# Self attention on one core: maxima on both sides of the values, four scores in a row two steps ahead

## The chip, the cores and the metric

The kernel runs on one core of a Trainium2 chip. The metric is the device time of one execution in microseconds, the lower the better; the profile adds the span of one profiled execution. TensorE multiplies matrices into PSUM, VectorE and ScalarE read PSUM, GpSimd works on SBUF, and SyncE issues most of the DMAs. The engines run on their own and wait for each other at semaphores.

## The reference

A decoder layer on x of 4 x 1024 x 256 in fp32: self attention with rotary embedding, cross attention to 77 context rows, and a quantised feed-forward part with a depthwise convolution, each followed by a layer norm of the sum with its input. Only self attention is changed, 16 heads of 16 dimensions, over the 1024 rows of each of the 4 batches:

```python
q = apply_rotary(q, cos, sin)
k = apply_rotary(k, cos, sin)
attn = jnp.einsum('bhqd,bhkd->bhqk', q, k) * scale
attn = jax.nn.softmax(attn, axis=-1)
out = jnp.einsum('bhqk,bhkd->bhqd', attn, v)
```

## The kernel before, in words

The program is a row of stages. `attention_inputs` makes queries, keys and values, each fp32 number of a query or key split into three bf16 parts; `self_attention`, the stage in question, makes the attention; two more stages do the rest.

`self_attention` works on groups of 4 heads (`HG`), so 4 groups (`NG`) in each of 4 batches (`NB`), 16 in all. The first three batches are a loop that the chip runs (`Fori`), the last is written out. A group is 16 steps: 2 halves of 512 queries (`HALF`), and in each half 8 tiles of 128 keys. `every_group` calls each engine's `body(b, gl, last)`.

In a step the kernel does four things, for two groups at once:

- Scores (`form_scores`, L513): for each head one bf16 matmul with the 128 keys on the rows and the 512 queries on the columns, into one bank of PSUM. Its 112 rows hold the parts of the operands, and two rows with the negated maximum of each query, so that the scores come out with the maximum taken off. `scores` is a ring of 3 banks; unit w of a group uses bank (64 gl + w) % 3, and waits until the exponential has read that bank.
- Exponentials (`exponential`, L635), on ScalarE: one for each head and step, 512 columns, into `probs`, which has 2 steps.
- Values (`values`, L527): the probabilities times the values, in fp32, which the trace shows as 8 matmuls a step; the four heads use four column groups of 32 of the array (`tile_position`) and gather in one bank, `acc`, over the 8 tiles of a half. A column of ones in the values gives the sum of the probabilities. ScalarE copies `acc` to SBUF after each half (`copy_sums`, L643).
- Maxima of the following group: TensorE forms its scores once more with the queries on the rows, 48 rows only (`max_pair`, L501). Two heads at a time go to different halves of the array's rows (`main_rows`), into two neighbouring banks. VectorE takes the maximum of both in one reduction over 128 x 1024 (`take_max`, L577). `for_max` has 2 x 2 banks. There are 32 such pairs in a group, 2 a step.

After steps 8 and 16 VectorE combines the maxima of a half (`combine`, L582), splits them in two bf16 parts and transposes them (`turn_rows`, L589 to L596); SyncE then writes them into the two rows of the queries (`store_max_rows`, L427). The following group's scores need them.

The order on TensorE is written out by hand. A step is: score 2, values of the step, a pair, scores 3 and 0, a pair, score 1, where scores 0 and 1 belong to the next step. On ScalarE it is four exponentials in the order of the heads, and in steps 8 and 16 the copy stands behind the second of them. VectorE takes the step's two maxima, then does the combining. SyncE's queue holds, for each group, the maximum rows of half 1, the load of the next values, 24 loads of queries and keys of a later group (`load_qk`, L77 and L79), the sums of half 0, the maximum rows of the next group's half 0, and the sums of half 1. PSUM has eight banks: 3 for `scores`, 4 for `for_max`, 1 for `acc`.

Of the kernel before, what the change touches and what calls it, by code (L numbers as in the profile page):

```python
# [6 lines left out]
ACT = mybir.ActivationFunctionType  # L7
# [4 lines left out]
P = 128  # L12
# [6 lines left out]
HG = 4  # L19
# [313 lines left out]
def self_attention(nc, t, u):  # L333
# [6 lines left out]
    with ExitStack() as ctx:  # L340
# [47 lines left out]

        UNITS = 64
        BATCH = NG * UNITS  # L390
        PAIRS = 32
        MAX_ROWS_LOAD = 16 * 4

        def after(b, gl, n=1):

            return b + (gl + n) // NG, (gl + n) % NG

        def unit_before(b, w):

            return BATCH * b + (w - 2 if w >= 3 else (0, -2, -1)[w])  # L400

# [3 lines left out]
        def _(sp):  # L405
# [10 lines left out]
            def load_v(b, gl, first):  # L416
                if not first:

                    sp.wait_ge(pv_done, 16 * (NG * b + gl - 1) + 2)
                sp.dma_start(v[gl % 2][:], t["values"][b, gl].rearrange("k p x -> p k x")).then_inc(v_in[gl % 2], 16)  # L420
# [68 lines left out]
        def _(pe):  # L489

            def max_pair(b, gl, n):

                half, pair, tile, keys = n // 16, n // 8 % 2, n // 2 % 4, n % 2
                if n == 0:
                    pe.wait_ge(qk_in[gl], QK_LOAD * (b + 1))

                pe.wait_ge(max_taken, PAIRS * (NG * b + gl - 1) + n + 1)
                for odd in range(2):
                    h = 2 * pair + odd
                    rows = main_rows(h)  # L500
# [4 lines left out]
            def form_scores(b, gl, w):  # L505

                half, tile, h = w // 32, w // 4 % 8, w % 4
                if w % 32 == 0:

                    pe.wait_ge(max_in[half], MAX_ROWS_LOAD * (NG * b + gl + 1) + 1)  # L510

                pe.wait_ge(exp_done, unit_before(b, UNITS * gl + w) + 3)
                nc.tensor.matmul(scores[:, (UNITS * gl + w) % 3], k[gl][0:KT_ROWS, h, tile * P:(tile + 1) * P],  # L513
                                 q[gl][0:KT_ROWS, half, h], start=True, stop=True).then_inc(scores_done, 1)

            def values(b, gl, step):
# [7 lines left out]

                pe.wait_ge(exp_done, UNITS * g + 4 * step + 4 + 3)
                for h in range(HG):
                    mm = nc.tensor.matmul(acc[VW * h:VW * (h + 1)], v[gl % 2][:, tile, h],  # L527
                                          probs[:, step % 2, h], start=(tile == 0), stop=(tile == 7),
                                          tile_position=(0, VW * h))
                mm.then_inc(pv_done, 1)  # L530

            def body(b, gl, last):
                following = after(b, gl)

                def score(step, h):
                    w = 4 * step + h
                    if w < UNITS:
                        form_scores(b, gl, w)
                    elif not last:
                        form_scores(*following, w - UNITS)  # L540
# [12 lines left out]
            for w in range(6):  # L553
                form_scores(0, 0, w)
            every_group(pe, body)
# [12 lines left out]
        def _(dve):  # L568

            dve.sem_inc(max_taken, 2)  # L570

            def take_max(b, gl, n):

                half, pair, tile, keys = n // 16, n // 8 % 2, n // 2 % 4, n % 2
                dve.wait_ge(max_scores, PAIRS * (NG * b + gl - 1) + n + 1)
                first = 8 * pair + tile
                nc.vector.tensor_reduce(halves[:, half, first:first + 5:4, keys], for_max[:, n % 2], AX.X,  # L577
                                        ALU.max).then_inc(max_taken, 1)

            def combine(b, gl, half):  # L580
                dve.wait_ge(max_taken, PAIRS * (NG * b + gl - 1) + 16 * (half + 1) + 2)
# [16 lines left out]
            def body(b, gl, last):  # L598
                following = after(b, gl)
                for step in range(1, 17):  # L600
                    if not last:
                        take_max(*following, 2 * step - 2)
                        take_max(*following, 2 * step - 1)
                    if isinstance(b, int) and gl == 1 and step == 1:
# [19 lines left out]
        def _(act):  # L624
            act.sem_inc(exp_done, 3)
            act.sem_inc(acc_free, 1)
            act.sem_inc(pv_done, 2)

            def exponential(b, gl, w):
                step, h = w // 4, w % 4  # L630
                act.wait_ge(scores_done, BATCH * b + UNITS * gl + w + 1 + 1)
                if h == 0:

                    act.wait_ge(pv_done, 16 * (NG * b + gl) + step + 1)
                nc.scalar.activation(probs[:, step % 2, h], scores[:, (UNITS * gl + w) % 3], ACT.Exp,  # L635
                                     scale=float(D) ** -0.5).then_inc(exp_done, 1)

            def copy_sums(b, gl, half):
                g = NG * b + gl

                act.wait_ge(pv_done, 16 * g + 8 * (half + 1) + 2)
                act.wait_ge(sums_out[half], 128 * g + 1)
                nc.scalar.copy(sums[:, half], acc[:]).then_inc(acc_free, 1)  # L643

            def body(b, gl, last):
                following = after(b, gl)
                for step in range(1, 17):
                    for h in range(HG):
                        if step < 16:
                            exponential(b, gl, 4 * step + h)  # L650
                        elif not last:
                            exponential(*following, h)
                        if h == 1 and step in (8, 16):
                            copy_sums(b, gl, step // 16)

            for w in range(4):
                exponential(0, 0, w)
            every_group(act, body)


# [925 lines left out]
```

## Time and profile before

| | us |
|---|---|
| median of 3 runs | 1764.04 |
| lowest and highest | 1760.83 and 1765.93 |
| the profiled execution, its own time | 1772.46 |
| its span in the profile | 1770.5 |
| self attention's share of that span, first score to last copy | 299 to 1048 |

In the rows below a time is in us from the start of the span. PE is TensorE, PEld its weight loads, DVE is VectorE, ACT is ScalarE, SPq the DMAs that SyncE issues. An entry in brackets is the time the engine idled before the row, and what the profile holds to have ended it; neighbouring instructions of one line are merged, with their count behind the x.

### The profile page before, as it was taken

Reading aid. Unit: us, or ns where it says so; the run is one execution under the profiler, and the core shown is the slowest. Engines: PE = TensorE matmul, PEld = TensorE weight load, DVE = VectorE, ACT = ScalarE, POOL = GpSimd, SP = SyncE. Lnnn points to the kernel's source line nnn. Section 1 sums busy time; section 2 is a strip of 40 time slices with the busy share of each in tenths; the row PEclk is TensorE's granted clock in tenths of the full one; section 3 lists DMA queues with packets and bytes.
Section 4 is the critical chain, followed back from the end, with each engine's and each line's share of the span. In section 5 each row is a group of like instructions: output and inputs, shape, how many; then the busy total and the mean of one; then the engine's idle time right before and its main releaser. Section 6 shows DMA issues by size and latency. Waiting matters only on the chain. (4 is left out here: it accounts for less than half of the span.)

```text
span 1770.5 us, 23598 instructions
## 1 busy us (share of the span) xinstructions
PE 1430.0 (81%) x6826; PEld 637.2 (36%) x6826; DVE 1306.5 (74%) x1775; ACT 911.8 (51%) x1472; POOL 433.7 (24%) x360
## 2 busy tenths in 40 slices
PE   5977575899989998999999977887767876877523
PEld 4844220122212221222222224665545555545402
DVE  3346587688878886888888725769877986887666
ACT  1223211577767775777777751237613751573170
POOL 2032211000000000000000003426473547446355
PEclk9988765899999998999999998999888988988756
DMA  7446732322222221122220122040004001100000
GB/s 228 203 160 232 222 135 63 100 58 55 56 57 53 56 55 49 39 57 55 56 80 13 45 88 73 0 130 1 1 29 126 0 0 38 44 1 0 16 8 24
DMA packets 98330, 119.80 MB, mean 68 GB/s; under 512 B 17120, under 2 KB 75424, under 8 KB 96160
## 3 DMA queue, kind: packets, MB, share of 16 engines
q1 hardware_dynamic: 95648, 109.95, 20.7%
q10 hardware_dynamic: 2560, 8.39, 1.2%
q8 instruction: 57, 0.93, 0.2%
q14 instruction: 65, 0.53, 0.1%
HBM read 69.46 MB, written 40.17 MB: 62 GB/s over the span
## 5 line engine op out<-in xcount | busy, mean ns | idle before, releaser
L577 DVE TENSOR_REDUCE halves<-self_for_max 128x2 f32<-128x1024 f32 x480 | 565.8, 1220 | 111.4 <-PE self_for_max L501 110.7
L635 ACT ACTIVATE self_probs<-self_scores 128x512 f32<-128x512 f32 x1024 | 530.7, 605 | 213.9 <-PE self_scores L513 209.8
L527 PE MATMUL self_acc<-self_probs,self_v 128*32 128x512 f32 x2048 | 281.8, 615 | 2.4 <-issue 1.4
L513 PE MATMUL self_scores<-self_q,self_k 112*128 112x512 bf16 x768 | 238.4, 386 | 8.7 <-ACT self_probs L635 4.0
L1068 PE MATMUL tok_y_ps<-tok_vo,tok_pT 128*128 128x256 f32 x640 | 163.4, 416 | 32.0 <-DVE tok_rp L1342 30.1
L501 PE MATMUL self_for_max<-self_k,self_q 48*128 48x512 bf16 x768 | 151.9, 392 | 15.3 <-DMA self_k<-parts 11.7
L563 POOL TENSOR_TENSOR x<-x,proj_b 128x2048 f32<-128x2048 f32 x1 | 4.5, 4523 | 630.4 <-DMA x<-in_x 630.4
L1068 PEld LDWEIGHTS tok_y_ps<-tok_vo,tok_pT 128*128 128x128 f32 x640 | 133.7, 212 | 64.7 <-DVE tok_rp L1342 27.3
L1025 PE MATMUL tok_s_ps<-tok_qk,tok_rT 128*128 128x462 f32 (+1 forms) x384 | 142.6, 522 | 5.4 <-DVE tok_e L1366 3.3
L501 PEld LDWEIGHTS self_for_max<-self_k,self_q 48*128 48x128 bf16 x768 | 37.0, 93 | 264.7 <-issue 239.6
L1054 PE MATMUL tok_t_ps<-ident,tok_e 128*128 128x128 f32 x320 | 56.4, 318 | 85.6 <-POOL tok_e L1270 57.4
L1184 ACT COPY tok_pT<-tok_t_ps 128x512 f32<-128x512 f32 (+1 forms) x96 | 46.4, 514 | 149.9 <-PE tok_t_ps L1054 148.7
L513 PEld LDWEIGHTS self_scores<-self_q,self_k 112*128 112x128 bf16 x768 | 58.8, 97 | 137.9 <-ACT self_probs L635 76.8
L1276 POOL TENSOR_TENSOR tok_cv<-tok_side,tok_cv 128x1024 f32<-128x1024 f32 x32 | 79.6, 2488 | 93.0 <-ACT tok_side L1195 92.7
L513 PE MATMUL self_scores<-q,k 112*128 112x512 bf16 x256 | 84.2, 407 | 17.7 <-ACT self_probs L635 9.0
L1025 PEld LDWEIGHTS tok_s_ps<-tok_qk,tok_rT 128*128 128x128 f32 x384 | 74.0, 195 | 67.0 <-issue 59.4
L1270 POOL TENSOR_TENSOR tok_e<-tok_e,tok_csum 128x1232 f32<-128x1232 f32 x32 | 78.4, 2451 | 64.3 <-DVE tok_csum L1376 64.3
L1304 POOL TENSOR_TENSOR tok_g<-tok_g,tok_rows 128x2048 f32<-128x2048 f32 x16 | 74.3, 4668 | 16.6 <-ACT tok_rows L1210 16.6
L1054 PEld LDWEIGHTS tok_t_ps<-ident,tok_e 128*128 128x128 f32 x320 | 40.4, 159 | 104.4 <-issue 42.2
L1191 ACT ACTIVATE tok_cv<-tok_hs,conv_b,tok_taps_dq 128x1024 f32<-128x1024 f32 x32 | 39.5, 1235 | 53.7 <-DVE tok_hs L1410 53.4
L279 POOL TENSOR_TENSOR qkv_by_cos<-qkv_plain,x 128x1024 f32<-128x1024 f32 x16 | 42.3, 2643 | 97.8 <-ACT qkv_plain L241 97.8
L527 PEld LDWEIGHTS self_acc<-self_probs,self_v 128*32 128x32 f32 x2048 | 41.0, 109 | 67.8 <-issue 60.5
(149 smaller groups left out, 1919.4 us busy)
## 6 DMA issues: line engine op xcount, KB each, us to landing
parts<-qkv_part SPq DMA_DIRECT2D x48, 256.0 KB, 2.5
self_q<-parts SPq DMA_DIRECT2D x144, 64.0 KB, 2.7
self_k<-parts SPq DMA_DIRECT2D x144, 64.0 KB, 2.4
qkv_swapped<-qkv_plain ACTq DMA_DIRECT2D x32, 256.0 KB, 2.4
values<-qkv_v_ext SPq DMA_DIRECT2D x32, 256.0 KB, 2.7
self_v<-values SPq DMA_DIRECT2D x16, 512.0 KB, 4.6
cross_vo<-cm_vo_out SPq DMA_DIRECT2D x4, 1280.0 KB, 4.5
tok_vo<-cross_vo SPq DMA_DIRECT2D x4, 1280.0 KB, 8.5
```

The costliest lines, as they stand in the source:

```text
L501: mm = nc.tensor.matmul(for_max[:, n % 2, odd], q[gl][rows, half, h, tile * P:(tile + 1) * P], k[gl][rows, h, keys * HALF:(keys + 1) * HAL ...
L513: nc.tensor.matmul(scores[:, (UNITS * gl + w) % 3], k[gl][0:KT_ROWS, h, tile * P:(tile + 1) * P], q[gl][0:KT_ROWS, half, h], start=True, s ...
L527: mm = nc.tensor.matmul(acc[VW * h:VW * (h + 1)], v[gl % 2][:, tile, h], probs[:, step % 2, h], start=(tile == 0), stop=(tile == 7), tile_ ...
L577: nc.vector.tensor_reduce(halves[:, half, first:first + 5:4, keys], for_max[:, n % 2], AX.X, ALU.max).then_inc(max_taken, 1)
L635: nc.scalar.activation(probs[:, step % 2, h], scores[:, (UNITS * gl + w) % 3], ACT.Exp, scale=float(D) ** -0.5).then_inc(exp_done, 1)
L1025: mm = nc.tensor.matmul(s_ps[:, j, 0:n], rT[:, c, k * P:(k + 1) * P], qk[:, c, BH * S * j:BH * S * j + n], start=(c == 0), stop=(c == CC - 1))
L1054: mm = nc.tensor.transpose(t_ps[:, chunk % 2, j % 4 * P:(j % 4 + 1) * P], e[:, k % 2, j * P:(j + 1) * P], ident[:])
L1068: mm = nc.tensor.matmul(y_ps[:], pT[:, k % 2, j], vo[:, j], start=(j == 0), stop=(j == JT - 1))
L1184: nc.scalar.copy(pT[:, k % 2, 4 * chunk:4 * chunk + n].rearrange("p j n -> p (j n)"), t_ps[:, chunk % 2, 0:n * P]).then_inc(s["pT_taken"], 1)
L1270: nc.gpsimd.tensor_tensor(heads, heads, csum[:, k % 2].unsqueeze(2).to_broadcast([P, H, S]), ALU.mult).then_inc(s["pn_done"], 1)
L1276: nc.gpsimd.tensor_tensor(cv[:, m % 2], side[:], cv[:, m % 2], ALU.add).then_inc(s["c2_done"], 1)
L1304: nc.gpsimd.tensor_tensor(g[part], g[part], rows[:, part[2]].unsqueeze(1).to_broadcast([P, FT // 2, HALF]), ALU.mult).then_inc(s["u_done"], 1)
```

## The change

TensorE's step becomes: a pair, the values, a pair, then the four scores of the step after the next in a row. Scores are formed two steps ahead of the values and not one and a half. `scores` gets 4 banks as 2 pairs; the exponential takes two heads at a time (128 x 1024), and a pair of scores waits until the exponential of its own pair, one step before, is done. `probs` gets 4 steps. `for_max` becomes a ring of 3 single banks; each matmul for a maximum counts up by itself, VectorE makes 4 reductions of 128 x 512 a step, and a pair waits until all earlier maxima but the last are taken (at the start of a batch, where the ring starts anew, all of them). The copy of the sums moves ahead of the step's exponentials.

```diff
-        probs = sb("probs", [P, 2, HG, HALF], F32)
+        probs = sb("probs", [P, 4, HG, HALF], F32)
...
-        scores = ps("scores", [P, 3, HALF])
-        for_max = ps("for_max", [P, 2, 2, HALF])
+        scores = ps("scores", [P, 2, 2, HALF])
+        for_max = ps("for_max", [P, 3, HALF])
...
-                pe.wait_ge(max_taken, PAIRS * (NG * b + gl - 1) + n + 1)
+                first = 1 if (gl, n) == (0, 0) else 0
+                pe.wait_ge(max_taken, MAXIMA * (NG * b + gl - 1) + 2 * n - 1 + first + 2)
                 for odd in range(2):
                     h = 2 * pair + odd
                     rows = main_rows(h)
-                    mm = nc.tensor.matmul(for_max[:, n % 2, odd], q[gl][rows, half, h, tile * P:(tile + 1) * P],
+                    mm = nc.tensor.matmul(for_max[:, (MAXIMA * gl + 2 * n + odd) % 3],
+                                          q[gl][rows, half, h, tile * P:(tile + 1) * P],
                                           k[gl][rows, h, keys * HALF:(keys + 1) * HALF], start=True, stop=True)
-                mm.then_inc(max_scores, 1)
+                    mm.then_inc(max_scores, 1)
...
+                for pair in range(2):
+
+                    pe.wait_ge(exp_done, UNITS * (NG * b + gl) + 2 * step + pair - 1 + 2)
+                    for odd in range(2):
+                        h = 2 * pair + odd
+                        mm = nc.tensor.matmul(scores[:, pair, odd], k[gl][0:KT_ROWS, h, tile * P:(tile + 1) * P],
+                                              q[gl][0:KT_ROWS, half, h], start=True, stop=True)
+                    mm.then_inc(scores_done, 1)
...
                 for step in range(1, 17):
-                    score(step, 2)
+                    if not last:
+                        max_pair(*following, 2 * step - 2)
                     values(b, gl, step - 1)
                     if not last:
-                        max_pair(*following, 2 * step - 2)
-                    score(step, 3)
-                    score(step + 1, 0)
-                    if not last:
                         max_pair(*following, 2 * step - 1)
-                    score(step + 1, 1)
-
-            for w in range(6):
-                form_scores(0, 0, w)
+                    if step < 15:
+                        form_scores(b, gl, step + 1)
+                    elif not last:
+                        form_scores(*following, step - 15)
+
+            for step in range(2):
+                form_scores(0, 0, step)
...
-                nc.vector.tensor_reduce(halves[:, half, first:first + 5:4, keys], for_max[:, n % 2], AX.X,
+                at = 8 * pair + 4 * odd + tile
+                dve.wait_ge(max_scores, MAXIMA * (NG * b + gl - 1) + m + 1)
+                nc.vector.tensor_reduce(halves[:, half, at, keys:keys + 1], for_max[:, (MAXIMA * gl + m) % 3], AX.X,
                                         ALU.max).then_inc(max_taken, 1)
...
-                nc.scalar.activation(probs[:, step % 2, h], scores[:, (UNITS * gl + w) % 3], ACT.Exp,
+                nc.scalar.activation(probs[:, step % 4, 2 * pair:2 * pair + 2], scores[:, pair], ACT.Exp,
                                      scale=float(D) ** -0.5).then_inc(exp_done, 1)
...
                 for step in range(1, 17):
-                    for h in range(HG):
-                        if step < 16:
-                            exponential(b, gl, 4 * step + h)
+                    if step in (8, 16):
+                        copy_sums(b, gl, step // 16)
+                    for pair in range(2):
+                        if step < 15:
+                            exponential(b, gl, step + 1, pair)
                         elif not last:
-                            exponential(*following, h)
-                        if h == 1 and step in (8, 16):
-                            copy_sums(b, gl, step // 16)
+                            exponential(*following, step - 15, pair)
```

The counts of the semaphores in `load_v`, `values`, `combine` and `copy_sums` follow suit.

## Rows read from the trace of the kernel before

**Rows 1.** The page, part 5: costliest groups of self attention, busy us, mean ns, idle before.
```profile
L577 DVE TENSOR_REDUCE halves<-self_for_max 128x2 f32<-128x1024 f32 x480 | 565.8, 1220 | 111.4 <-PE self_for_max L501 110.7
L635 ACT ACTIVATE self_probs<-self_scores 128x512 f32<-128x512 f32 x1024 | 530.7, 605 | 213.9 <-PE self_scores L513 209.8
...
L513 PE MATMUL self_scores<-self_q,self_k 112*128 112x512 bf16 x768 | 238.4, 386 | 8.7 <-ACT self_probs L635 4.0
L501 PE MATMUL self_for_max<-self_k,self_q 48*128 48x512 bf16 x768 | 151.9, 392 | 15.3 <-DMA self_k<-parts 11.7
```

**Rows 2.** Table of stretches, an ordinary group of batch 1, from values to values.
```profile
594.30:638.60 44.30, 43.97 (x261) 10.47 (x262) 39.00 (x41) 33.99 (x68) 0.00 (x0) 1.00 0.22 55
```

The columns are the stretch, its length, the busy time of TensorE, its weight loads, VectorE, ScalarE and GpSimd with instructions, the granted clock, the share of the DMA engines and GB/s.

**Rows 3.** Timeline, a plain step: start us, us, instruction, idle before in brackets.
```profile
603.72 0.61 PE L513 MATMUL self_scores<-self_q,self_k 112*128 112x512 bf16 x2
...
604.15 2.06 ACT L635 ACTIVATE self_probs<-self_scores 128x512 f32<-128x512 f32 x4 [0.66 <-PE self_scores L513]
...
604.26 0.39 PE L501 MATMUL self_for_max<-self_k,self_q 48*128 48x512 bf16 x2
...
604.58 0.61 PE L513 MATMUL self_scores<-self_q,self_k 112*128 112x512 bf16 x2
...
605.12 1.07 PE L527 MATMUL self_acc<-self_probs,self_v 128*32 128x512 f32 x8
...
606.12 0.39 PE L501 MATMUL self_for_max<-self_k,self_q 48*128 48x512 bf16 x2
...
606.44 0.39 PE L513 MATMUL self_scores<-self_q,self_k 112*128 112x512 bf16 x1
606.55 1.23 DVE L577 TENSOR_REDUCE halves<-self_for_max 128x2 f32<-128x1024 f32 x1 [0.36 <-PE self_for_max L501]
```

**Rows 4.** Timeline, step 8 of the same group, with the copy and the combining.
```profile
613.28 1.06 PE L527 MATMUL self_acc<-self_probs,self_v 128*32 128x512 f32 x8
...
614.49 0.58 ACT L643 COPY self_sums<-self_acc 128x512 f32<-128x512 f32 x1 [0.61 <-PE self_acc L527]
...
614.71 2.36 DVE L577 TENSOR_REDUCE halves<-self_for_max 128x2 f32<-128x1024 f32 x2 [0.36 <-PE self_for_max L501]
614.98 2.56 ACT L635 ACTIVATE self_probs<-self_scores 128x512 f32<-128x512 f32 x5
...
615.63 0.10 PEld L513 LDWEIGHTS self_scores<-self_q,self_k 112*128 112x128 bf16 x1 [0.40 <-ACT self_probs L635]
...
616.44 1.07 PE L527 MATMUL self_acc<-self_probs,self_v 128*32 128x512 f32 x8
...
617.98 2.34 DVE L577 TENSOR_REDUCE halves<-self_for_max 128x2 f32<-128x1024 f32 x2
```

**Rows 5.** Timeline of VectorE in the stage before: two reductions of 512.
```profile
270.06 1.28 DVE L320 TENSOR_REDUCE halves<-qkv_for_max 128x1 f32<-128x512 f32 x2
```

**Rows 6.** Timeline of ScalarE in the stage before: two operations of 1024.
```profile
112.01 1.06 ACT L256 ACTIVATE qkv_part<-qkv_rest 128x1024 bf16<-128x1024 f32 x1 [1.26 <-issue]
112.98 1.04 ACT L252 ACTIVATE qkv_part<-qkv_by_cos 128x1024 bf16<-128x1024 f32 x1
```

**Rows 7.** Timeline at the end of batch 0, around the jump of the loop.
```profile
493.45 0.39 PE L513 MATMUL self_scores<-q,k 112*128 112x512 bf16 x1 [0.69 <-ACT self_probs L635]
...
500.73 0.54 PE L513 MATMUL self_scores<-q,k 112*128 112x512 bf16 x1 [3.44 <-ACT self_probs L635]
...
503.95 1.07 PE L527 MATMUL self_acc<-self_probs,self_v 128*32 128x512 f32 x3 [0.83 <-issue]
```

**Rows 8.** Timeline of the last group, which has no maxima to form.
```profile
1040.78 2.06 ACT L635 ACTIVATE self_probs<-self_scores 128x512 f32<-128x512 f32 x4 [0.33 <-PE self_scores L513]
...
1041.43 0.39 PE L513 MATMUL self_scores<-self_q,self_k 112*128 112x512 bf16 x1 [0.26 <-ACT self_probs L635]
...
1043.17 1.08 ACT L635 ACTIVATE self_probs<-self_scores 128x512 f32<-128x512 f32 x2 [0.33 <-PE self_scores L513]
```

**Rows 9.** Timeline of group 0, step 15: the next group's first score.
```profile
359.66 0.39 PE L513 MATMUL self_scores<-self_q,self_k 112*128 112x512 bf16 x1 [0.93 <-DMA self_q<-self_max_rows_t]
```

More of the change, by code:

```diff
@@ L387, in every_group @@
                 body(NB - 1, gl, gl == NG - 1)
-        UNITS = 64
-        BATCH = NG * UNITS
-        PAIRS = 32
+        UNITS = 32
+        MAXIMA = 64
         MAX_ROWS_LOAD = 16 * 4
@@ L500, in max_pair, with form_scores @@
                     rows = main_rows(h)
-                    mm = nc.tensor.matmul(for_max[:, n % 2, odd], q[gl][rows, half, h, tile * P:(tile + 1) * P],
+                    mm = nc.tensor.matmul(for_max[:, (MAXIMA * gl + 2 * n + odd) % 3],
+                                          q[gl][rows, half, h, tile * P:(tile + 1) * P],
                                           k[gl][rows, h, keys * HALF:(keys + 1) * HALF], start=True, stop=True)
-                mm.then_inc(max_scores, 1)
-            def form_scores(b, gl, w):
-                half, tile, h = w // 32, w // 4 % 8, w % 4
-                if w % 32 == 0:
+                    mm.then_inc(max_scores, 1)
+            def form_scores(b, gl, step):
+                half, tile = step // 8, step % 8
+                if step % 8 == 0:
                     pe.wait_ge(max_in[half], MAX_ROWS_LOAD * (NG * b + gl + 1) + 1)
-                pe.wait_ge(exp_done, unit_before(b, UNITS * gl + w) + 3)
-                nc.tensor.matmul(scores[:, (UNITS * gl + w) % 3], k[gl][0:KT_ROWS, h, tile * P:(tile + 1) * P],
-                                 q[gl][0:KT_ROWS, half, h], start=True, stop=True).then_inc(scores_done, 1)
+                for pair in range(2):
[5 more added lines that the diff above has]
+                    mm.then_inc(scores_done, 1)
             def values(b, gl, step):
@@ L601, in body @@
                     if not last:
-                        take_max(*following, 2 * step - 2)
-                        take_max(*following, 2 * step - 1)
+                        for m in range(4 * step - 4, 4 * step):
+                            take_max(*following, m)
                     if isinstance(b, int) and gl == 1 and step == 1:
@@ L624, in _, with exponential @@
         def _(act):
-            act.sem_inc(exp_done, 3)
+            act.sem_inc(exp_done, 2)
             act.sem_inc(acc_free, 1)
[L627 to L632, printed above, removed]
+            act.sem_inc(pv_done, 4)
+            def exponential(b, gl, step, pair):
+                act.wait_ge(scores_done, UNITS * (NG * b + gl) + 2 * step + pair + 1 + 1)
+                if pair == 0:
                     act.wait_ge(pv_done, 16 * (NG * b + gl) + step + 1)
-                nc.scalar.activation(probs[:, step % 2, h], scores[:, (UNITS * gl + w) % 3], ACT.Exp,
+                nc.scalar.activation(probs[:, step % 4, 2 * pair:2 * pair + 2], scores[:, pair], ACT.Exp,
                                      scale=float(D) ** -0.5).then_inc(exp_done, 1)
@@ L639, in copy_sums @@
                 g = NG * b + gl
-                act.wait_ge(pv_done, 16 * g + 8 * (half + 1) + 2)
+                act.wait_ge(pv_done, 16 * g + 8 * (half + 1) + 4)
                 act.wait_ge(sums_out[half], 128 * g + 1)
@@ L647, in body @@
                 for step in range(1, 17):
-                    for h in range(HG):
-                        if step < 16:
-                            exponential(b, gl, 4 * step + h)
-                        elif not last:
-                            exponential(*following, h)
-                        if h == 1 and step in (8, 16):
-                            copy_sums(b, gl, step // 16)
-            for w in range(4):
-                exponential(0, 0, w)
+                    if step in (8, 16):
[3 more added lines that the diff above has]
+                            exponential(b, gl, step + 1, pair)
+                        elif not last:
+                            exponential(*following, step - 15, pair)
+            for step in range(2):
+                for pair in range(2):
+                    exponential(0, 0, step, pair)
             every_group(act, body)
```

21 lines of the change are left out of this document (6 added, 15 removed).

## The prediction

> **What bounds the kernel now.** I read the page first: the costliest groups of the self attention stage [rows 1]. They say what work there is, not what sets the pace: VectorE takes maxima for 565.8 us, ScalarE exponentials for 530.7 us, and TensorE has its matmuls for scores and maxima beside those for values. The table of stretches settles it for one ordinary group of four heads: of 44.30 us (values to values) TensorE is busy 43.97, VectorE 39.00, ScalarE 33.99, at full granted clock [rows 2]. So TensorE is the bound, and the question is what its 2.72 us per step consist of.
>
> The timeline of a plain step shows that [rows 3]. From start to start: two scores 0.54 (603.72 to 604.26), a pair for maxima 0.32, two scores 0.54, values 1.00 (605.12 to 606.12), a pair 0.32; together 2.72, which is also 606.44 - 603.72. TensorE waits for nobody here. Two scores in a row are busy 0.61 and one 0.39, so the second starts 0.22 after the first; but the work after the second starts 0.32 after it. A pair, whose two matmuls run side by side on different rows of the array, also takes 0.32. So the last matmul before another kind of work holds the array 0.10 longer than one that is followed by its own kind. A step has five such changes.
>
> Next the steps that are longer. In steps 8 and 16 the copy of the sums sits between exponentials: it starts at 614.49, the exponentials behind it are late, and a score waits 0.40 for one, then another [rows 4]. From values at 613.28 to values at 616.44 is 3.16, that is 0.44 over a plain step. Over the group the two such steps are 44.30 - 16 x 2.72 = 0.78 over; as the ends of that stretch are read to 0.1, I take 0.80 a group. At the end of a batch a score waits 0.69 more because the ring of three score banks starts anew (256 is no multiple of 3), and behind the loop's jump TensorE idles 3.44 and 0.83 [rows 7].
>
> **The change, part by part.**
> *Order on TensorE.* New: pair 0.32, values 1.00, pair 0.32, four scores 3 x 0.22 + 0.32 = 0.98; together 2.62. Four changes of kind where there were five, 0.10 less per step. No row shows a pair followed by values. Bounds: 0.22, if nothing is paid (step 2.52), and 0.42, if it costs double (step 2.72, no gain). I take 0.32, since pair to scores, scores to pair and scores to values all cost the same 0.10 in the rows, whichever two the change is between. In 15 groups that form maxima, 16 steps each: 240 x 0.10 = -24.0 us (0 to -48).
>
> *Maxima.* Two reductions of 1024 become four of 512. Two of 512 back to back took 1.28 in the previous stage [rows 5], one takes 0.69, so they start 0.59 apart; I use 0.60. A step is 2.40 of VectorE against 2.62 of TensorE: still no bound on average. But the ring shrinks from four banks to three, and a pair may now start only when all but the last earlier maximum is taken. Put pair A at 0. A reduction starts 0.43 after its pair (606.12 to 606.55 in [rows 3]) and frees its bank 0.69 + 0.05 later; the 0.05 is what lies between an exponential's end (1040.78 + 0.60) and the score that waits for it (1041.43) in [rows 8]. A0 starts at 0.43, A1 at 1.03; the bank that pair B needs is free at 1.17, and TensorE arrives at 1.32. B0 starts at 1.75, B1 at 2.35; free at 2.49, and the next pair A comes at 2.62. No wait, with 0.13 to spare.
>
> *The work behind the maxima.* After step 8 and 16 VectorE reduces, casts, subtracts and transposes before the next maximum: the last reduction ends at 614.71 + 2.36 = 617.07 and the next starts at 617.98, 0.91 later [rows 4]. Before, two whole pairs of banks and 0.36 of idle time per step cover that. Now: B1 ends at 3.04, the next A0 starts at 3.95 and frees its bank at 4.69, while the pair B behind it is wanted at 2.62 + 1.32 = 3.94. TensorE stands 0.75 in the next step; queued behind are the four scores, then ScalarE. One step on, all is caught up (the next B0 starts at 5.17 and frees at 5.91, pair A is wanted at 6.00). 30 halves, two of them beside the jump's fetch stall: 28 x 0.75 = +21.0 us. Bounds: 0, if something I miss covers it, and 1.0, if it adds in full with the lost start-up.
>
> *Exponentials.* Two of 1024 for four of 512. Four took 2.06, so 0.485 apart, 1.94 a step. None of 1024 is in the stage; in the previous stage two ScalarE copies of 1024 start 0.97 apart and take 1.04 to 1.06 [rows 6]. Two are 1.94 again: no gain, no loss. The chain score, both exponentials, score of the next step but one: 0.66 (0.22, then 604.15 - 603.72 in [rows 3]) + 0.97 + 1.1 + 0.05 = 2.78 to the second half, and 2.16 more for TensorE's order back to the first: 4.94 for two steps, 2.47 each, under 2.62. So ScalarE stays covered.
>
> *The copy ahead of the exponentials.* With scores two steps ahead, the step's second exponential starts 0.3 after its values do (a score pair started 1.31 ahead of them, plus 0.65 and 0.97), so the copy starts at 1.3 and the next exponential can at 1.3 + 0.49 = 1.8 (614.49 to 614.98 in [rows 4]). The first new pair of scores is ready at 1.97. Nothing waits. That takes back 0.80 in each of 15 groups: -12.0 us. Next in line to be late is the combining above, already counted.
>
> *Ring reset at the end of a batch.* Scores have two fixed pairs of banks now: -0.8 x 3 = -2.4 us. The reset moves to the maxima, at a point where VectorE is behind anyway (counted).
>
> *Last group, without maxima.* Exponentials set the pace (a score waits 0.26 for one), 1043.17 - 1040.78 = 2.39 a step, since each score waits for its single bank [rows 8]. New: 2.78 + 1.53 for two steps, 2.16 each; with its copy step about -4.0 us.
>
> *Losses.* The first maxima wait 11.7 us for keys [rows 1]; the first values now stand behind that wait, and two more scores ahead of it: +1.0. In group 0 the scores of the next group already wait 0.93 for their maximum rows, whose time is set by SP's queue of loads, which is not shortened [rows 9]; what group 0 gains by then is waited for: +1.2. One reciprocal on VectorE in the last batch finds a shallower ring: +0.5. SP's other waits keep their slack; its transfers are the same in number and order.
>
> *Sum:* -24.0 - 12.0 + 21.0 - 2.4 - 4.0 + 1.0 + 1.2 + 0.5 = -18.7 us. Against the profiled execution (span 1770.5 and 2 us around it, time 1772.46) that is 1753.8; this execution was 8.4 above the median of the runs, 1764.04, from which the forecast is 1745.
>
> **A page's figure.** Two 512-wide reductions start 0.59 apart in [rows 5]. The Trainium skill, "VectorE: DVE Perf Modes", section on the TRN2 errata, gives a VectorE operation out of PSUM 120 cycles plus one per element at 0.96 GHz; estimated from that page, a reduction of 512 is 0.66 us, four are 2.63, and VectorE would be the bound by a hair. The trace disagrees with that page by 0.07 us. What such a spacing would do is the second case below.
>
> **The rivals.**
> 1. *As worked out*, 1745, own range 1737 to 1753. Chance 0.57.
> 2. *VectorE becomes the bound, mildly.* Reductions spaced 0.66: a half is 32 x 0.66 + 0.91 = 22.03 against the 8 x 2.62 + 0.75 = 21.71 of the forecast; 0.32 x 30 = 9.6 more, 1754.6. For it: in [rows 5] the pair was an isolated one, and waits between VectorE and TensorE now come twice as often. That it would be so by the Trainium skill is the paragraph above. Chance 0.13.
> 3. *VectorE becomes the bound, fully (slower).* If reductions do not overlap and take their 0.69 each: 22.08 + 0.91 = 22.99 a half, 1.28 x 30 = 38 more, 1783. It decides against the change from a spacing of 0.67 on (22.35 a half). Against it: the 1.28 for two, and 2.36 for two of 1024 whose own time is 1.22 each. Chance 0.09, and 0.02 for a loop jump whose fetch falls worse.
> 4. *The change of kind is not saved.* A pair ahead of values costs 0.42: 24 more, 1769, within 0.3% of no change. Chance 0.11.
> 5. *More is saved:* the stall behind the combining is covered, 21 less, 1724. Nothing in the rows covers it; a pair that pays nothing ahead of values (24 less) would come to much the same. Chance 0.08.
>
> **How the numbers follow.** A difference under 0.3% (5.3 us) can't be told from none. Faster by more (under 1758.7): cases 1, 2, 5, 0.78. Same: case 4, 0.11. Slower: case 3, 0.11. The range 1733 to 1760 holds cases 1 and 2 with their edges and the upper part of 5 and the lower part of 4; left out are 3, most of 4 and of 5.
>
> **What the profile after would show.** A plain step of 2.62 from values to values; a pair followed by values 0.32 later; four scores with starts 0.22 apart; VectorE reductions of 512 in twos 0.60 apart with idle of about 0.1 before each two; steps 9 and 1 longer by 0.75 with a pair waiting for VectorE; no wait at the copies; a last group of 2.16 a step; an ordinary group of 43.4 instead of 44.3. The forecast is wrong if VectorE shows no idle time between plain steps, if a pair ahead of values takes 0.42, or if the granted clock falls behind the new stalls of 0.75, which are longer than the 0.40 and 0.69 after which it stayed full in these rows.

## The result, and the profile after

| | median, us | ratio to before, 95% interval |
|---|---|---|
| before | 1764.57 | |
| after | 1746.45 | 0.989 (0.9865 to 0.9915) |

The change makes the kernel 1.1% faster, 18.1 us by the medians; 1745 was forecast. The profiled execution has a span of 1748.0 us against 1770.5, 22.5 less, and nearly all of that lies in self attention: from the first pair for maxima to the last values it ran from 316.5 to 1046.7 before, 730.2 us, and runs from 316.4 to 1024.3 after, 707.9. This length, 22.3 us shorter, is used below to compare executions, because the start of the stage moves by up to 8 us from one execution to the next.

The page's costliest groups of the stage, after; the columns are those of [rows 1]:

```profile
L572 DVE TENSOR_REDUCE halves<-self_for_max 128x1 f32<-128x512 f32 x960 | 614.7, 685 | 44.8 <-PE self_for_max L497 38.0
L629 ACT ACTIVATE self_probs<-self_scores 128x1024 f32<-128x1024 f32 x512 | 496.1, 1021 | 243.5 <-PE self_scores L513 243.4
...
L513 PE MATMUL self_scores<-self_q,self_k 112*128 112x512 bf16 x768 | 201.8, 384 | 3.8 <-DMA self_q<-self_max_rows_t 3.2
...
L497 PE MATMUL self_for_max<-self_k,self_q 48*128 48x512 bf16 x768 | 151.9, 392 | 36.7 <-DVE halves L572 15.9
```

VectorE works 49 us longer than in [rows 1], and TensorE is faster all the same. TensorE's idle time ahead of pairs is 36.7 where it was 15.3, and the releaser named first is VectorE, no longer the load of keys. An ordinary group in the table of stretches, the one that answers to [rows 2]:

```profile
544.60:587.70 43.10, 41.88 (x258) 10.54 (x256) 42.28 (x73) 31.96 (x35) 0.00 (x0) 1.00 0.24 57
```

43.10 us instead of 44.30 (43.4 was forecast). VectorE is busy for 42.28 of them, TensorE for 41.88: at this resolution one can't see any more which of them sets the pace. The granted clock is 1.00, with a stall behind both halves in the stretch. The timeline shows which engine waits. A plain step, to be laid beside [rows 3]:

```profile
603.68 0.39 PE L497 MATMUL self_for_max<-self_k,self_q 48*128 48x512 bf16 x2
...
604.00 1.06 PE L528 MATMUL self_acc<-self_probs,self_v 128*32 128x512 f32 x8
...
605.00 0.39 PE L497 MATMUL self_for_max<-self_k,self_q 48*128 48x512 bf16 x2
...
605.32 1.04 PE L513 MATMUL self_scores<-self_q,self_k 112*128 112x512 bf16 x4
606.04 1.94 ACT L629 ACTIVATE self_probs<-self_scores 128x1024 f32<-128x1024 f32 x2 [0.67 <-PE self_scores L513]
...
606.29 0.39 PE L497 MATMUL self_for_max<-self_k,self_q 48*128 48x512 bf16 x2
```

Pair to values 0.32, values to pair 1.00, pair to scores 0.32, four scores 0.97: 2.61 a step, and no bracket on a TensorE matmul. The combining in step 8, and the step behind it, to be laid beside [rows 4]:

```profile
608.03 1.29 DVE L572 TENSOR_REDUCE halves<-self_for_max 128x1 f32<-128x512 f32 x2
...
609.22 1.06 PE L528 MATMUL self_acc<-self_probs,self_v 128*32 128x512 f32 x8
609.36 0.19 DVE L577 TENSOR_REDUCE neg_max<-halves 128x16 f32<-128x32 f32 x1
...
610.09 0.21 DVE L591 STREAM_TRANSPOSE self_max_rows_t<-self_parts_max 128x32 bf16<-128x32 bf16 x1
610.23 5.74 DVE L572 TENSOR_REDUCE halves<-self_for_max 128x1 f32<-128x512 f32 x9
...
610.96 0.39 PE L497 MATMUL self_for_max<-self_k,self_q 48*128 48x512 bf16 x2 [0.67 <-DVE halves L572]
...
612.57 1.06 PE L528 MATMUL self_acc<-self_probs,self_v 128*32 128x512 f32 x8
```

The last reduction ends at 609.32 and the next starts at 610.23, 0.91 later. The pair behind the values waits for it at 610.96, and the step, values to values, is 612.57 - 609.22 = 3.35, 0.74 over a plain one. Nothing waits at the copy any more (ScalarE's copy of this group starts at 607.87 and the exponentials behind it at 608.65). At the end of group 0 the rows of the maxima are late, to be laid beside [rows 9]:

```profile
355.62 2.69 SPq L422 DMA_DIRECT2D self_q<-self_max_rows_t  x4
...
359.51 1.03 PE L513 MATMUL self_scores<-self_q,self_k 112*128 112x512 bf16 x4 [2.57 <-DMA self_q<-self_max_rows_t]
...
360.79 1.93 PE L528 MATMUL self_acc<-self_probs,self_v 128*32 128x512 f32 x8
```

The wait is 2.57 us where it was 0.93, and behind it values take 1.93 instead of 1.06: TensorE had been idle and its granted clock was down from 2.4 to 1.2 GHz (0.81 on average from 356 to 365).

### The profile page after: what moved, and what is told of

It reads as the page before. It is cut to its first block and busy times, and to the rows that moved or that the text cites. A ratio compares the mean times of both kernels' runs of the same rounds, so it can differ in the third digit from the quotient of the medians.

```text
span 1748.0 us, 23007 instructions
## 1 busy us (share of the span) xinstructions
PE 1393.0 (80%) x6813; PEld 639.0 (37%) x6826; DVE 1355.5 (78%) x2255; ACT 877.2 (50%) x960; POOL 434.1 (25%) x360
## 5 line engine op out<-in xcount | busy, mean ns | idle before, releaser
L572 DVE TENSOR_REDUCE halves<-self_for_max 128x1 f32<-128x512 f32 x960 | 614.7, 685 | 44.8 <-PE self_for_max L497 38.0
L629 ACT ACTIVATE self_probs<-self_scores 128x1024 f32<-128x1024 f32 x512 | 496.1, 1021 | 243.5 <-PE self_scores L513 243.4
L528 PE MATMUL self_acc<-self_probs,self_v 128*32 128x512 f32 x2048 | 277.9, 615 | 6.5 <-issue 5.9
L513 PE MATMUL self_scores<-self_q,self_k 112*128 112x512 bf16 x768 | 201.8, 384 | 3.8 <-DMA self_q<-self_max_rows_t 3.2
L497 PE MATMUL self_for_max<-self_k,self_q 48*128 48x512 bf16 x768 | 151.9, 392 | 36.7 <-DVE halves L572 15.9
L513 PE MATMUL self_scores<-q,k 112*128 112x512 bf16 x256 | 69.9, 397 | 8.0 <-DMA q<-self_max_rows_t 7.7
```

What stands on the lines that cost most here:

```text
L497: mm = nc.tensor.matmul(for_max[:, (MAXIMA * gl + 2 * n + odd) % 3], q[gl][rows, half, h, tile * P:(tile + 1) * P], k[gl][rows, h, keys * ...
L513: mm = nc.tensor.matmul(scores[:, pair, odd], k[gl][0:KT_ROWS, h, tile * P:(tile + 1) * P], q[gl][0:KT_ROWS, half, h], start=True, stop=True)
L572: nc.vector.tensor_reduce(halves[:, half, at, keys:keys + 1], for_max[:, (MAXIMA * gl + m) % 3], AX.X, ALU.max).then_inc(max_taken, 1)
L629: nc.scalar.activation(probs[:, step % 4, 2 * pair:2 * pair + 2], scores[:, pair], ACT.Exp, scale=float(D) ** -0.5).then_inc(exp_done, 1)
```

## The experiments

Each kernel was timed in rounds with the kernel before on the same chip, and profiled once. "Stage" is the length defined above. The medians of the kernel before in those rounds were 1764.57 us beside the changed kernel, 1768.61 beside the next four and 1766.59 beside the last four; each ratio is to its own, so kernels of different rounds are compared by the ratio or by the stage.

| kernel | median, us | ratio to before, 95% interval | stage, us |
|---|---|---|---|
| before | 1764.57 | 1 | 730.2 |
| after | 1746.45 | 0.989 (0.9865 to 0.9915) | 707.9 |
| spread_combine | 1727.18 | 0.9753 (0.9718 to 0.9788) | 693.7 |
| rows_first | 1744.49 | 0.9864 (0.983 to 0.9898) | 704.0 |
| copy_between | 1759.40 | 0.9948 (0.9928 to 0.9967) | 720.7 |
| dve_extra | 1744.67 | 0.9869 (0.9829 to 0.9909) | 707.6 |
| dve_fifth | 1768.36 | 1.0004 (0.9982 to 1.0025) | 735.3 |
| five_changes | 1782.11 | 1.0086 (1.0053 to 1.0119) | 749.4 |
| exp512 | 1742.29 | 0.9859 (0.9824 to 0.9894) | 704.7 |
| best_recip | 1719.55 | 0.9725 (0.9699 to 0.9752) | 679.9 |

**The small work of VectorE, taken apart** (spread_combine). `turn_rows` is split in three, with its waits, and called between the reductions:

```diff
+                    whose, half = ((b, gl), 1) if step < 9 else (following, 0)
+                    if step < 9 or not last:
+                        late = {(0, 1): high_part, (0, 3): low_part, (1, 1): turn}
+                    else:
+                        late = {}
+                    for i in range(4):
+                        if not last:
+                            take_max(*following, 4 * step - 4 + i)
+                        if ((step - 1) % 8, i) in late:
+                            late[(step - 1) % 8, i](*whose, half)
...
                     if step in (8, 16):
                         combine(*following, step // 16)
-                        turn_rows(*following, step // 16)
```

> The changed kernel, with VectorE's four small operations behind the maxima of a half no longer in a row: the combining stays at the end of step 8 or 16, the cast comes after the second maximum of the next step, the subtraction after its fourth, the transpose after the second maximum of the step after that. Nothing is left out. Theory (the three-bank ring lets the 0.91 us of small work reach TensorE): of the 0.62 to 0.74 us that the steps after a combining are too long, at most 0.25 are left; some 28 halves, so 10 to 17 us less than the changed kernel, near 1732 us. Rival (those long steps come from something else at the turn of a half, the copy of the sums for one): steps 1 and 9 stay at 3.2 to 3.35 us and the time stays within 2 us of 1746.

The stage is 14.2 us shorter than after, although the late rows of group 0 cost more here (its steps 15 and 16 are 5.6 us over plain ones, 4.2 after). The same place in its timeline:

```profile
606.85 0.19 DVE L578 TENSOR_REDUCE neg_max<-halves 128x16 f32<-128x32 f32 x1
606.95 1.28 DVE L573 TENSOR_REDUCE halves<-self_for_max 128x1 f32<-128x512 f32 x2
...
608.15 0.17 DVE L584 CAST self_parts_max<-neg_max 128x16 bf16<-128x16 f32 x1
608.22 1.28 DVE L573 TENSOR_REDUCE halves<-self_for_max 128x1 f32<-128x512 f32 x2
...
609.32 1.06 PE L528 MATMUL self_acc<-self_probs,self_v 128*32 128x512 f32 x8
609.42 0.17 DVE L589 TENSOR_TENSOR self_parts_max<-neg_max,self_parts_max 128x16 bf16<-128x16 f32 x1
609.50 1.28 DVE L573 TENSOR_REDUCE halves<-self_for_max 128x1 f32<-128x512 f32 x2
```

The next reduction starts 0.07 to 0.10 behind each small operation, where the four in a row held it up by 0.91, and the stretch of an ordinary group is sixteen plain steps:

```profile
544.10:585.80 41.70, 41.70 (x258) 10.49 (x256) 41.25 (x73) 31.89 (x35) 0.00 (x0) 1.00 0.23 59
```

TensorE is busy for all 41.70 us. So the stall behind the combining came from the small work standing in one place: the operations are the same. In a row they start 0.20 to 0.31 apart, each needing the result of the one ahead; one by one they cost 0.07 to 0.10 each, which the 0.21 us that VectorE has to spare in a step covers. How much of the gain is the smaller cost and how much the spare time, this run does not separate. What the three-bank ring still costs is its reset: the step before a batch's last group stays at 3.09, 0.48 over a plain one, three times.

**SyncE's order** (rows_first).

```diff
-                store_sums(b, gl, 0)
                 if not last:
                     store_max_rows(*after(b, gl), 0)
+                store_sums(b, gl, 0)
                 store_sums(b, gl, 1)
```

> The changed kernel, with the store of the next group's maximum rows of half 0 put ahead of the store of the sums of half 0 in SyncE's queue. Theory (group 0's scores wait 2.57 us because the rows stand behind eight stores of sums that took 4.1 us to issue): that wait goes, and the half clock after it with it, together about 4 us in group 0 and nothing elsewhere. Rival (the rows are late because of the 24 loads ahead of both): the wait stays at 2 us or more. The total is expected 3 to 4 us lower, about 1742.

```profile
349.15 2.71 SPq L422 DMA_DIRECT2D self_q<-self_max_rows_t  x4
...
352.08 0.37 SPq L430 DMA_DIRECT2D attn<-self_sums  x1
...
355.23 1.04 PE L513 MATMUL self_scores<-self_q,self_k 112*128 112x512 bf16 x4
```

The rows go out at 349.15, right behind the last load (348.46); in the changed kernel eight stores of sums, from 351.52 to 355.5, stood between the last load (350.80) and the rows. The score behind them waits for nothing: steps 15 and 16 of group 0 are plain ones, where they were 4.2 us longer. The stage is 3.9 us shorter. By the medians alone the 4 us could not be told, and one trace is weak evidence for the amount: in executions with the queue's old order the same two steps are 1.3 (exp512), 3.7 (dve_extra) and 5.6 us (spread_combine) over plain ones, and 0.1 in five_changes, whose longer steps leave the rows more time. That the wait is gone with the new order shows here and in best_recip.

**The copy back between the exponentials** (copy_between).

```diff
                 for step in range(1, 17):
-                    if step in (8, 16):
-                        copy_sums(b, gl, step // 16)
                     for pair in range(2):
...
+                        if pair == 0 and step in (8, 16):
+                            copy_sums(b, gl, step // 16)
```

> The changed kernel, with the copy of the sums back between the two exponentials of its step. Theory: the copy then starts only 2.89 us after the values of its step and the next values, which need the bank, wait 0.92 us; as the combining's stall falls into the same step and is hidden behind it, the net is 0.2 to 0.3 us per half in 30 halves and about 0.9 in each half of the last group: 7 to 9 us more, near 1754. Rival A (the copy's place costs nothing once scores are two steps ahead): no change. Rival B (both stalls add): 0.92 x 32 = 29 us more.

```profile
613.20 1.02 ACT L629 ACTIVATE self_probs<-self_scores 128x1024 f32<-128x1024 f32 x1 [0.67 <-PE self_scores L513]
...
614.12 0.58 ACT L637 COPY self_sums<-self_acc 128x512 f32<-128x512 f32 x1
...
614.75 1.06 PE L528 MATMUL self_acc<-self_probs,self_v 128*32 128x512 f32 x8 [0.91 <-ACT self_sums L637]
...
615.75 0.39 PE L497 MATMUL self_for_max<-self_k,self_q 48*128 48x512 bf16 x2
```

The values wait 0.91, the pair behind them no longer waits: two stalls in one step, of which the longer counts. An ordinary group is 43.7 instead of 43.1, 0.3 us a half, the stage 12.8 longer, somewhat more than the 7 to 9 expected (group 0, the group with the reciprocal and the last group grew by 1.1 to 2.7 each). So the copy's place still matters with scores two steps ahead. Whether the copy ahead of the exponentials would have been enough with scores one and a half steps ahead was not tried.

**How near VectorE is to the bound** (dve_extra, dve_fifth). First a memset of one column after every maximum, 960 in all:

```diff
                                         ALU.max).then_inc(max_taken, 1)
+                nc.vector.memset(idle[:, m:m + 1], 0.0)
```

> The changed kernel with 960 tiny memsets (one column) on VectorE, one after each maximum; their output is not used. It measures how near VectorE is to being the bound. By the prediction's working a step is the larger of TensorE's 2.61 us and four times the spacing of the reductions, 0.60, so 0.21 us a step are free. If a memset takes 0.06 us or more from start to start, four of them use that up: at 0.06 a step is 2.64, at 0.10 it is 2.80 (45 us more over 240 steps), and VectorE shows no idle time in plain steps. Rival (small operations disappear beside the reductions, or VectorE has more room than worked out): the step stays at 2.61 us and the time at 1746.

```profile
602.54 0.69 DVE L573 TENSOR_REDUCE halves<-self_for_max 128x1 f32<-128x512 f32 x1
...
603.18 0.06 DVE L575 MEMSET self_idle<- 128x1 f32 x1
603.22 1.30 DVE L573 TENSOR_REDUCE halves<-self_for_max 128x1 f32<-128x512 f32 x2
```

VectorE did not become the bound: plain steps stay at 2.61 and the stage at 707.6. The memsets are there, 0.06 us each, but they begin before the reduction ahead of them has ended (603.18 against 603.23) and hold up the one behind them by about 0.01. A start-to-start spacing can't be found by adding the duration of a small operation, and this run could not show how near the bound is. Then one real reduction more a step:

```diff
                             take_max(*following, m)
+                            if m % 4 == 1:
+                                nc.vector.tensor_reduce(more_max[:, step - 1:step], more[:], AX.X, ALU.max)
```

> The changed kernel with one more reduction on VectorE in each step of the 15 groups that form maxima, over 256 columns of SBUF, after the second maximum; its output is not used. One-column memsets had vanished beside the reductions, so this one is large enough to count: a reduction of 512 starts the next 0.60 later, of 1024 1.14 later, so 256 columns should hold VectorE 0.33. Theory (a step is the larger of TensorE's 2.61 and VectorE's sum): 2.40 + 0.33 = 2.73 to 2.75 a step, 30 us more over 240 steps, and VectorE without idle time. Rival (TensorE stays the bound, the small ring does not matter): 2.61 and 1746. Rival (the three-bank ring adds its own wait, since the reduction stands between the two pairs): up to 2.61 + 0.33 = 2.94 a step, 79 us more.

```profile
611.30 0.39 PE L500 MATMUL self_for_max<-self_k,self_q 48*128 48x512 bf16 x2
...
612.96 0.41 DVE L603 TENSOR_REDUCE self_more_max<-self_more 128x1 f32<-128x256 f32 x1
613.28 2.47 DVE L575 TENSOR_REDUCE halves<-self_for_max 128x1 f32<-128x512 f32 x4
...
614.02 0.39 PE L500 MATMUL self_for_max<-self_k,self_q 48*128 48x512 bf16 x2
```

The next reduction starts 0.32 later, VectorE has next to no idle time left (busy for 45.36 of the 45.80 us from 594.60 to 640.40), and a plain step is 2.72 (614.02 - 611.30). That is 2.40 + 0.32: a step is the longer of TensorE's 2.61 and VectorE's sum, and in plain steps the ring adds nothing of its own. The stage is 27.4 us longer, against the 30 expected, and the kernel is back at the time of before. So the change worked with 0.21 us of VectorE to spare a step, and 0.32 more would have taken back all of it.

**A fifth change of kind** (five_changes). The same matmuls, in the order pair, values, one score, pair, three scores:

```diff
+                    def form(heads):
+                        if step < 15:
+                            form_scores(b, gl, step + 1, heads)
+                        elif not last:
+                            form_scores(*following, step - 15, heads)
+
                     if not last:
                         max_pair(*following, 2 * step - 2)
                     values(b, gl, step - 1)
+                    form((0,))
                     if not last:
                         max_pair(*following, 2 * step - 1)
-                    if step < 15:
-                        form_scores(b, gl, step + 1)
-                    elif not last:
-                        form_scores(*following, step - 15)
+                    form((1, 2, 3))
```

> The changed kernel with TensorE's step written as pair, values, one score, pair, three scores: the same matmuls with five changes of kind where the changed kernel has four. Theory: the change of kind alone makes a step 2.71, and because the second pair is then issued at 1.64 and the next first pair needs the bank that VectorE frees 1.17 later, the ring makes it 2.81, with a wait of about 0.1 for VectorE ahead of the first pair of a step. So 48 us more than the changed kernel over 240 steps, 1794, slower than the kernel before. Rival (a change of kind costs nothing, the 0.10 saved came from elsewhere): the second pair is issued at 1.54, the step is 2.71 by the ring alone. Rival (neither matters): 2.61.

```profile
609.73 0.39 PE L497 MATMUL self_for_max<-self_k,self_q 48*128 48x512 bf16 x2
...
611.05 0.39 PE L512 MATMUL self_scores<-self_q,self_k 112*128 112x512 bf16 x1
...
611.37 0.39 PE L497 MATMUL self_for_max<-self_k,self_q 48*128 48x512 bf16 x2
...
612.54 0.10 PEld L497 LDWEIGHTS self_for_max<-self_k,self_q 48*128 48x128 bf16 x2 [0.52 <-DVE halves L576]
612.54 0.39 PE L497 MATMUL self_for_max<-self_k,self_q 48*128 48x512 bf16 x2
```

The second pair comes 1.64 behind the first, the single score holding the array 0.32 between its two neighbours, and the next first pair 1.17 behind that: 2.81 a step, both halves of the expectation. The stage is 41.5 us longer (48 were expected; the longer step hides part of the stall behind the combining, which in a half is now 0.56 and 0.35). This order would have made the kernel slower than before, and it shows the other side of the small ring: the pairs must be at least 1.17 apart both ways, and of the two orders tried only pair, values, pair gives that without a wait.

**The form of the exponential** (exp512).

```diff
-                nc.scalar.activation(probs[:, step % 4, 2 * pair:2 * pair + 2], scores[:, pair], ACT.Exp,
-                                     scale=float(D) ** -0.5).then_inc(exp_done, 1)
+                for odd in range(2):
+                    e = nc.scalar.activation(probs[:, step % 4, 2 * pair + odd], scores[:, pair, odd], ACT.Exp,
+                                             scale=float(D) ** -0.5)
+                e.then_inc(exp_done, 1)
```

> The changed kernel with four exponentials of 512 columns a step for two of 1024, waits and buffers as they are. The prediction said that the form is worth nothing (1.94 us a step either way). In the trace after, two of 1024 took 1.94 with 1.02 each, so start 0.92 apart, 1.84 a step, and four of 512 at 0.485 would be 1.94: 0.10 more of ScalarE, all of it beside TensorE in plain steps. Theory: steps stay at 2.61, the last group, which ScalarE does set, gets about 0.05 to 0.1 us a step longer, 1 to 2 us in all, so within 0.2% of 1746. Rival (the wide form is part of the gain): over 1750.

Plain steps stay at 2.61. The last group grows from 31.7 to 32.5 us. The stage as a whole is 3.2 shorter than after, in places that the edit does not touch and that differ from one execution to the next: group 0, whose rows landed earlier (46.4 us from its first values to the next group's, against 48.0), the groups on both sides of the two loop jumps (2.2 together) and the group with the reciprocal (0.8). Beyond the 0.8 us of the last group the wide form is no part of the gain.

**The three together** (best_recip): the spread, SyncE's order, and the reciprocal in six pieces.

```diff
+                        if isinstance(b, int) and gl == 1 and 4 <= step < 10 and i == 1:
+                            now = slice(64 * (step - 4), 64 * (step - 3))
+                            dve.wait_ge(den_in, 16 * (NB - 1))
+                            flat = all_sums[:].rearrange("p b n -> p (b n)")
+                            nc.vector.reciprocal(flat[:, now], flat[:, now]).then_inc(inverted, 1)
```

> The changed kernel with three edits together: VectorE's small operations behind the maxima spread over the next steps, the maximum rows stored ahead of the sums, and the one reciprocal of 384 columns of the last batch in six pieces of 64, one in each of steps 4 to 9 of its group. Nothing is left out. Measured apart, the first left no long step at the turn of a half (13.8 us less span than the changed kernel), and the second took 3.9 us off group 0. The reciprocal now costs 8.17 + 3.47 - 2 x 2.61 = 6.4 us in group 13; in pieces of 0.45 us against 0.21 us free a step it should cost 6 x 0.25 = 1.5. If the three add: 1746 - 17 - 4 - 5 = 1720 us, range 1714 to 1727. Rival (what is won at one place is waited for at the next, a loop jump or a load): no better than the spread alone, 1727.

1719.55 us, 2.7% under before. The stage is 28.0 us shorter than after: 14.2 for the spread; 5.7 for SyncE's order, which is worth more behind the spread (group 0 takes 43.3 us instead of 49.0); 5.0 for the reciprocal, whose group takes 43.1 us instead of the 48.2 with the spread alone; and 3.1 are left, which lie around the loop jumps, whose length differs from one execution to the next.

The group with the reciprocal, first in the changed kernel and then here:

```profile
900.30:949.50 49.20, 44.41 (x261) 10.74 (x259) 44.67 (x74) 31.94 (x35) 4.53 (x1) 0.93 0.20 54
...
878.50:921.60 43.10, 42.20 (x261) 10.50 (x259) 42.80 (x79) 32.05 (x35) 4.53 (x1) 1.00 0.22 61
```

In group 13 the granted clock is now 1.00; with the reciprocal in one piece it was 0.93 in the changed kernel: TensorE stood idle for 3.69 us behind it, up to 908.25, and was at 1.2 GHz from 907 to 914.

## Why the prediction was right, point by point

- *The order on TensorE.* 2.62 a step forecast, 2.61 measured. The price of a pair ahead of values, which no row before showed, is 0.32 as taken. The gain is 0.11 x 240 = 26 us against the 24 of the sum. Pairs and values take what they took; what shrank is the scores, from 2 x 0.54 to 0.97. Rival 4 did not come about, nor did the free pair of rival 5. That changes of kind are what is saved is what five_changes supports: a score that stands alone holds the array for 0.32. The prediction counted 0.10 for the change behind a pair too; the rows show only that a pair holds the array for 0.32, not that 0.10 of it is the change. The sum does not need it.
- *Maxima.* Reductions start 0.60 or 0.61 apart where none waits (two in 1.29, one 0.685 on average), and VectorE is not the bound: rivals 2 and 3 did not come about. dve_fifth shows the mechanism of these rivals to be real, at 2.72 a step. The 0.66 us that were estimated from the Trainium skill ("VectorE: DVE Perf Modes", section on the TRN2 errata) for a reduction of 512 are over the spacing in both traces, and the measurement decides.
- *The stall behind the combining.* 0.75 a half forecast. Measured over a plain step: 0.74 behind step 8 (0.62 in the last batch), 0.62 behind step 16, where the small work takes 0.80 and not the 0.91 that the sum took from step 8 of one group. It stands in 27 halves and not 28, since no pair follows the last combining. By the steps of the trace it comes to some 18.6 us in all, against 21.0. The granted clock did not fall behind these stalls. Rival 5, that they would be covered, is out; spread_combine shows them to be this work's, by removing both.
- *The copy and the score ring's reset.* All the extra time of the steps with a copy is gone (11.8 us, 12.0 forecast), and the 0.86 at each batch's end (2.6 us, 2.4 forecast). copy_between shows that the copy's place is needed for this. The reset of the ring for maxima costs 0.48 in the step before a batch's last group and takes 0.41 off the step behind it; both are counted in the 18.6. So it comes to 0.07 each, close to the nothing that the prediction gave it; without the stall to hide in, in spread_combine, the 0.48 stands alone.
- *Exponentials.* "No gain, no loss" holds where TensorE sets the pace. The spacing of two of 1024 is 0.92, not 0.97, which makes the last group's steps 2.20 and 1.97 in turn, 2.09 on average instead of the forecast 2.16: 4.6 us instead of 4.0. Only 0.8 of that is the wide form (exp512); that the rest comes from the buffers and the scores formed earlier is argued, not tried.
- *Losses.* The start and group 0: group 1's values start 1.1 us later than before, although group 0's steps should have gained some 1.8; so 2.9, against 1.0 + 1.2. The term was a little small, because behind the longer wait for the rows came 1.2 GHz, about 1.6 us. The reciprocal: its two long steps are 6.2 us over plain ones against 5.3, 1.0 lost where 0.5 was taken. Neither measured loss is firm: with VectorE's work unchanged, those two long steps are 5.1 us over plain ones in rows_first and 5.4 in exp512, and the late rows of group 0 vary as said above.
- *The loop jumps* were taken as unchanged. The steps around them are 8.0 and 10.8 us over plain ones, against 8.3 and 10.4. Of the latter 0.7 is the copy of their step 16, which the 11.8 above counts too, so the jumps take 0.8 more.

The sum of these measured terms is -26.4 + 18.6 - 11.8 - 2.6 - 4.6 + 2.9 + 1.0 + 0.8 = -22.1, beside the -22.3 of the stage; the forecast sum was -18.7. Both the 22.3 of the stage and the 18.1 of the medians are inside the interval, 15 to 24 us. That the medians gave 18.1, so near the 18.7, is in part luck: by the trace the change was worth 3.6 us more than forecast, mainly because the order gave 2.4 more and the stall cost 2.4 less, while the losses and the jumps took 2.0 more than forecast. The mechanism of the main terms is as forecast.

What stays open is the length of the small work. The trace shows where it differs: the transpose starts 0.31 behind the subtraction in step 8 (609.78 to 610.09) and 0.21 behind it in step 16 (588.29 to 588.50), and in the last group of batch 0 the cast starts 0.46 behind the combining (472.41 to 472.87) instead of 0.22, which is the stall of 0.97 there. Why was not tried. Nor was "two steps ahead" alone, without the other parts.

## What to carry to other kernels

When two engines pass a small ring back and forth, work out the time at which each bank is wanted and freed, step by step; averages (2.40 against 2.61) only say that it can work, and the rare chain of small dependent operations between two long ones decides the rest. Such a chain is cheap when its links are put one by one between the long operations. And on TensorE count the changes from one kind of matmul to another as well as the matmuls: five or four a step was worth 26 us of 1764.

## What was not expected of the hardware

- 960 memsets of one column on VectorE between reductions of 512 held up the reduction behind them by only 0.01 us, though each has a row of 0.06 us; the stage did not grow (707.6 against 707.9 us). A cast of 16 columns between reductions costs 0.07 (spread_combine), while in a chain with its neighbours it costs 0.2.
- TensorE kept its 2.4 GHz through idle times of 0.91 us in copy_between, twice a group (granted clock 1.00 from 549.2 to 592.9), and was given 1.2 GHz after the one of 2.57 us in group 0 of the changed kernel.
